# Attention layer and quantised FFN on 8 cores: loads of x and w1 started by ScalarE, the last projection block reordered, the first head pair's tiles loaded before the barrier

## The diff under test

Starting the loads of x and w1 passes from SyncE to ScalarE, in whose order they stand behind work that has already freed their buffers; SyncE keeps the stores. The w1 buffers become four of 1024 columns instead of two of 2048, and their sums are spread over blocks 1 to 6. Weights load before the constants that are needed late, Wv in two halves by output column, and the rest of the rotary tables after Wv. In the last block all K projections come ahead of V, and the steps that work out the softmax shift and the w1 scale stand among the last V products. Kp, Qp and one Vp move into memory that lives through both stages; K and Q of the first two head pairs and V of the first are loaded by SyncE before the barrier, the last four key tiles of V by themselves. The cast of Wo moves from the first stage to chunk 64 of the weight loads in the second, and VectorE's wait for the biases moves behind the first query block.

```diff
+        Kp = [mk(st_all, f"Kp{i}", [128, S], BF16) for i in range(2)]
+        Qp = [mk(st_all, f"Qp{i}", [128, 512], BF16) for i in range(2)]
+        Vp = [mk(st_all, "Vp0", [128, NKT, VW], BF16)]
+        DK = [SM["dK0"], SM["dK1"]]
+        DV = [SM["dV0"], SM["dV1"]]
...
         vst = [mk(st_A, f"vst{i}", [128, NP, 4, VW], BF16) for i in range(2)]
-        w1a = [mk(st_A, f"w1a{i}", [128, 2048]) for i in range(2)]
-        junk = mk(st_A, "junk", [128, 2048], BF16)
+        w1a = [mk(st_A, f"w1a{i}", [128, 1024]) for i in range(4)]
...
+        def v_unit(v):
+
+            tb, r = divmod(v, 8)
+            if tb == 0:
+                return tb, r % 4, r // 4
+            return tb, r // 2, r % 2
+
+        def kv_pair(e, b):
+            qb, m = divmod(b, NP)
+            e.dma_start(out=Kp[b % 2][:],
+                        in_=kscr[2 * m:2 * m + 2].rearrange(
+                            "h a f s -> (h a f) s")).then_inc(DK[b % 2], 16)
+            e.dma_start(out=Qp[b % 2][:],
+                        in_=qscr[2 * m:2 * m + 2, :, :,
+                                 qb * 512:(qb + 1) * 512].rearrange(
+                            "h a f s -> (h a f) s")).then_inc(DK[b % 2], 16)
+
...
+            def store_kq(n):
+                tb, kind, i = KQ[n]
+                scr = kscr if kind == "k" else qscr
+                e.wait_ge(SM["vKR"], n + 1)
+                for part in range(2):
+                    e.dma_start(
+                        out=scr[4 * i:4 * i + 4, part, :,
+                                tb * 512:(tb + 1) * 512],
+                        in_=kcs[n % 6][:, part, :],
+                    ).then_inc(KSEM[n % 6], 16)
+
+            def store_v(tb, m, sem):
+                e.dma_start(out=vscr[m, :, 4 * tb:4 * tb + 4, :],
+                            in_=vst[tb % 2][:, m, :, :]).then_inc(sem, 16)
...
-            e.wait_ge(SM["dWq"], 32)
-            e.dma_start(out=cos_s[:, 512:S], in_=cosT[:, 512:S]
-                        ).then_inc(SM["dCS"], 16)
-            e.dma_start(out=sin_s[:, 512:S], in_=sinT[:, 512:S]
-                        ).then_inc(SM["dCS"], 16)
-            for tb in range(NTB):
-                for i in range(4):
-                    t = 4 * (tb + 2) + i
-                    if t < NKT:
-                        e.wait_ge(SM["gZ"] if t >= 12 else SM["vZ"],
-                                  t - 11 if t >= 12 else t - 7)
-                        e.dma_start(out=xs[t % 8][:],
-                                    in_=x_tm[t * 128:(t + 1) * 128, :]
-                                    ).then_inc(XSEM[t % 8], 16)
-                for hf in range(2):
-                    ch = 2 * tb + hf
-                    if ch >= 2:
-                        e.wait_ge(SM["aW1"], ch - 1)
-                    e.dma_start(
-                        out=w1a[ch % 2][:],
-                        in_=w1T[(ch // 2) * 128:(ch // 2 + 1) * 128,
-                                (ch % 2) * 2048:(ch % 2 + 1) * 2048],
-                    ).then_inc(SM["dA0" if ch % 2 == 0 else "dA1"], 16)
...
-                for n in range(NKQ):
+            for n in range(4):
+                store_kq(n)
+            e.wait_ge(SM["dWv0"], 16)
+            load_rot(512, 2048, SM["dCS1"])
+            for n in range(4, 8):
+                store_kq(n)
+            e.wait_ge(SM["dWv1"], 16)
+            load_rot(2048, S, SM["dCS2"])
+            for tb in range(NTB - 1):
+                for n in range(8, NKQ):
                     if KQ[n][0] == tb:
-                        _, kind, i = KQ[n]
-                        scr = kscr if kind == "k" else qscr
-                        e.wait_ge(SM["vKR"], n + 1)
-                        for part in range(2):
-                            e.dma_start(
-                                out=scr[4 * i:4 * i + 4, part, :,
-                                        tb * 512:(tb + 1) * 512],
-                                in_=kcs[n % 6][:, part, :],
-                            ).then_inc(KSEM[n % 6], 16)
+                        store_kq(n)
                 e.wait_ge(SM["aVE"], 8 * (tb + 1))
                 for m in range(NP):
-                    e.dma_start(
-                        out=vscr[m, :, 4 * tb:4 * tb + 4, :],
-                        in_=vst[tb % 2][:, m, :, :],
-                    ).then_inc(SM["dVS0" if tb % 2 == 0 else "dVS1"], 16)
+                    store_v(tb, m, VSEM[tb % 2])
+            for n in range(NKQ - 4, NKQ):
+                store_kq(n)
             for i in range(6):
                 e.wait_ge(KSEM[i], 32 * len(range(i, NKQ, 6)))
-            e.wait_ge(SM["dVS0"], 16 * NP * (NTB // 2))
-            e.wait_ge(SM["dVS1"], 16 * NP * (NTB // 2))
+            kv_pair(e, 0)
+            e.wait_ge(VSEM[0], 16 * NP * 4)
+            e.wait_ge(VSEM[1], 16 * NP * 3)
+            e.dma_start(out=Vp[0][:, 0:NKT - 4, :],
+                        in_=vscr[0, :, 0:NKT - 4, :]).then_inc(DV[0], 16)
+            kv_pair(e, 1)
+            e.wait_ge(SM["aVE"], 8 * NTB)
+            store_v(NTB - 1, 0, SM["dVS7"])
+            for m in range(1, NP):
+                store_v(NTB - 1, m, VSEM[1])
+            e.wait_ge(SM["dVS7"], 16)
+            e.dma_start(out=Vp[0][:, NKT - 4:NKT, :],
+                        in_=vscr[0, :, NKT - 4:NKT, :]
+                        ).then_inc(SM["dV7"], 16)
+            e.wait_ge(VSEM[1], 16 * (NP * 3 + NP - 1))
 
         @block.gpsimd
         def _(e):
...
-            e.dma_start(out=eye_b[:], in_=eyef).then_inc(SM["dEYE"], 16)
+            e.dma_start(out=eye_b[:], in_=eyef).then_inc(SM["dEYB"], 16)
+            load_w(wkE, wk_b, SM["dWk"])
+            e.dma_start(out=hb_b[:], in_=hblk).then_inc(SM["dEYE"], 16)
+            load_w(wqE, wq_b, SM["dWq"])
+            for hf in range(2):
+                e.dma_start(
+                    out=wv_b[:, :, hf * 512:(hf + 1) * 512],
+                    in_=wvT[:, hf * 512:(hf + 1) * 512].rearrange(
+                        "(c p) f -> p c f", p=128)
+                ).then_inc(SM["dWv0" if hf == 0 else "dWv1"], 16)
             e.dma_start(out=eye_h[:], in_=eyef).then_inc(SM["dEYE"], 16)
-            e.dma_start(out=hb_b[:], in_=hblk).then_inc(SM["dEYE"], 16)
-            load_w(wkE, wk_b, SM["dWk"])
-            load_w(wqE, wq_b, SM["dWq"])
-            load_w(wvT, wv_b, SM["dWv"])
...
                                 ).then_inc(SM["gZ"], 1)
-                if t == 8:
-                    e.dma_start(out=woscr, in_=woT).then_inc(SM["dWOS"], 16)
-            e.wait_ge(SM["dWOS"], 16)
 
...
@@ -462,10 +501,31 @@
                 e.activation(dst[:, :, 128:192], src[:, :, 64:128], AF.Copy
                              ).then_inc(SM["aVE"], 1)
 
+            def load_x(t):
+                if t >= NKT:
+                    return
+                if t < 12:
+                    e.wait_ge(SM["vZ"], t - 7)
+                else:
+                    e.wait_ge(SM["gZ"], t - 11)
+                e.dma_start(out=xs[t % 8][:],
+                            in_=x_tm[t * 128:(t + 1) * 128, :]
+                            ).then_inc(XSEM[t % 8], 16)
+
+            def load_w1(ch):
+                if ch >= 32:
+                    return
+                if ch >= 4:
+                    e.wait_ge(SM["aW1"], ch - 3)
+                e.dma_start(
+                    out=w1a[ch % 4][:],
+                    in_=w1T[(ch // 4) * 128:(ch // 4 + 1) * 128,
+                            (ch % 4) * 1024:(ch % 4 + 1) * 1024],
+                ).then_inc(ASEM[ch % 4], 16)
+
             def w1abs(ch):
-                e.wait_ge(SM["dA0" if ch % 2 == 0 else "dA1"],
-                          16 * (ch // 2 + 1))
-                e.activation(junk[:], w1a[ch % 2][:], AF.Abs,
+                e.wait_ge(ASEM[ch % 4], 16 * (ch // 4 + 1))
+                e.activation(w1a[ch % 4][:], w1a[ch % 4][:], AF.Abs,
                              accum_out=w1sum[:, ch:ch + 1]
                              ).then_inc(SM["aW1"], 1)
...
                 evac_z(4 + i)
+                load_x(12 + i)
                 evac_v(2 * i + 1)
-                if i % 2 == 1:
-                    w1abs(i // 2)
-            n = 8
-            for tb in range(1, NTB):
+                if i == 1:
+                    rstd(8)
+            for ch in range(4):
+                load_w1(ch)
+            n, ch, fresh = 8, 0, 0
+            for tb in range(1, NTB - 1):
                 for i in range(4):
                     square(n)
                     n += 1
+                    for c in range(fresh, ch):
+                        load_w1(c + 4)
+                    fresh = ch
...
                     if tb < NQB:
                         square(n)
                         n += 1
                     rstd(4 * (tb + 1) + i + 1)
                     evac_z(4 * (tb + 1) + i)
+                    load_x(4 * (tb + 3) + i)
                     evac_v(8 * tb + 2 * i + 1)
-                    if i % 2 == 1:
-                        w1abs(2 * tb + i // 2)
```

(101 more changed lines are left out.)

2 lines of the change are left out of this document (removed), and 5 rows, old and new, of the table SEMS.

## What the kernel has to compute

```python
# x: (4, 4096, 1024), 16 heads of 64; w1: (4096, 1024), w2: (1024, 4096)
def attn(x):                                   # called on layernorm(x)
    q, k, v = x @ Wq.T, x @ Wk.T, x @ Wv.T
    q = q * cos - jnp.roll(q, 1, axis=-1) * sin        # rotary, k alike
    ...
    scores = jnp.einsum('bhqd,bhkd->bhqk', q, k) / math.sqrt(hd)
    ctx = jnp.einsum('bhqk,bhkd->bhqd', softmax(scores), v)
    return ctx @ Wo.T
def weight_quant(w):
    scale = 1.0 / jnp.clip(jnp.mean(jnp.abs(w)), 1e-05)
    return jnp.clip(jnp.round(w * scale), -1.0, 1.0) / scale
def bitlinear(x, w, b):
    return act_quant(rmsnorm(x)) @ weight_quant(w).T + b
x = x + attn(layernorm(x))
x = x + bitlinear(gelu(bitlinear(layernorm(x), w1, b1)), w2, b2)
```

## Baseline

| | us |
|---|---|
| time before, median of 3 runs | 2017.32 (2016.34 to 2023.71) |
| the profiled execution's own time | 2029.04 |
| its span, slowest of 8 cores (core 4) | 2027.5 (the eight: 1999.0 to 2027.5) |
| TensorE busy | 1702.7 (84%) |
| ScalarE busy | 1356.3 (67%) |
| VectorE busy | 1012.5 (50%) |

### Its profile

One profiled execution on the slowest core, in us unless ns is written; L12 is line 12 of the kernel. 1 busy time (PEld: TensorE's weight loads), 2 busy tenths in 40 slices (PEclk: granted clock), 3 DMA queues, 4 the chain that ended last, 5 costly groups with the idle time before them and its releaser, 6 DMA issues.

```text
span 2027.5 us, 32923 instructions; the slowest of 8 cores (1999.0 to 2027.5 us)
## 1 busy us (share of the span) xinstructions
PE 1702.7 (84%) x10298; PEld 702.2 (35%) x10298; DVE 1012.5 (50%) x1334; ACT 1356.3 (67%) x1484; POOL 220.9 (11%) x186
## 2 busy tenths in 40 slices
PE   4668789658888998999999898999998989977787
PEld 1224333223333333333333333333333333333443
DVE  6245433157999545435435535435544345266542
ACT  2334354759999878787787876778877767752432
POOL 2223351111112000000000000000000000000100
PEclk9789877779999999999999998999998999989888
DMA  9667665787788421122141111123322111030000
GB/s 209 188 175 213 217 200 173 250 268 253 248 266 264 164 76 56 55 66 66 55 149 55 66 56 65 56 66 103 134 77 66 55 65 46 21 94 0 21 11 21
DMA packets 70062, 237.70 MB, mean 117 GB/s; under 512 B 6480, under 2 KB 33232, under 8 KB 59216
## 3 DMA queue, kind: packets, MB, share of 16 engines
q1 hardware_dynamic: 47792, 162.09, 24.7%
q0 software_dynamic: 22112, 73.51, 12.7%
HBM read 208.40 MB, written 35.65 MB: 120 GB/s over the span
## 4 chain that ended last, share of the span: by engine, by line
PE 50%; ACT 14%; DVE 9%; SPq 9%; DMA 7%; issue 6%; DVEq 4%; POOL 1%; ACTq 1%; POOLq 0%
PE PS L861 11%; ACT Et L984 10%; PE PS L779 8%; PE PS L808 8%; PE PS L797 7%; PE PS L895 7%; SPq L275 6%; PE PS L551 2%; PE PS L832 2%; DMA h<-w2T 2%; DMA b2b<-b2r 2%; ACT h L957 1%; DMA wq_b<-wqE 1%; DVE hm L1113 1%; DVE q2s L1109 1%
## 5 line engine op out<-in xcount | busy, mean ns | idle before, releaser
L984 ACT ACTIVATE Et<-PS,negG 128x1024 bf16<-128x1024 f32 x1024 | 1067.8, 1136 | 285.2 <-PE PS L782 195.3
L779 PE MATMUL PS<-Qp,Kp 64*128 64x512 bf16 x1024 | 393.3, 387 | 92.9 <-ACT Et L984 63.2
L782 PE MATMUL PS<-Qp,Kp 64*128 64x512 bf16 x1024 | 398.9, 393 | 0.0
L797 PE MATMUL PS<-Et,Vp 64*128 64x512 bf16 x1024 | 318.4, 392 | 61.8 <-DVEq L1014 49.7
L800 PE MATMUL PS<-Et,Vp 64*128 64x512 bf16 x1024 | 321.3, 397 | 0.0
L811 PE MATMUL PS<-Et,Vp 64*128 64x512 bf16 x1024 | 314.8, 394 | 0.0
L808 PE MATMUL PS<-Et,Vp 64*128 64x512 bf16 x1024 | 310.3, 388 | 0.3
L861 PE MATMUL PS<-w1q,q1f 128*128 128x512 fp8e4 x1024 | 255.8, 388 | 21.3 <-DVE q1f L1159 21.3
L1165 DVE SCALAR_TENSOR_TENSOR h<-PS,c1o,b1b 128x512 f32<-128x512 f32 x128 | 96.0, 750 | 322.9 <-PE PS L861 321.7
L895 PE MATMUL PS<-w2q,q2f 128*128 128x512 fp8e4 x1024 | 242.5, 384 | 1.6 <-ACT q2f L999 1.6
L779 PEld LDWEIGHTS PS<-Qp,Kp 64*128 64x128 bf16 x1024 | 95.9, 94 | 380.2 <-issue 346.2
(11 more groups left out here) (132 smaller groups left out, 1871.0 us busy)
## 6 DMA issues: line engine op xcount, KB each, us to landing
Vp<-vscr SPq DMA_DIRECT2D x32, 1536.0 KB, 8.4
Kp<-kscr SPq DMA_DIRECT2D x32, 1024.0 KB, 5.9
h<-w2T POOLq DMA_DIRECT2D x64, 512.0 KB, 5.6
xs<-x_tm SPq DMA_DIRECT2D x32, 512.0 KB, 11.4
w1a<-w1T SPq DMA_DIRECT2D x16, 1024.0 KB, 14.9
h<-w1T POOLq DMA_DIRECT2D x32, 512.0 KB, 5.6
vscr<-vst SPq DMA_DIRECT2D x64, 192.0 KB, 3.5
kscr<-kcs SPq DMA_DIRECT2D x64, 128.0 KB
```

The source lines that it names most:

```text
L779: e.matmul(Sp[it % 2][:, 0:512], K[0:64, j * 128:(j + 1) * 128], Q[0:64, :], start=True, stop=True, tile_position=(0, 0), skip_group_check ...
L782: e.matmul(Sp[it % 2][:, 512:1024], K[64:128, j * 128:(j + 1) * 128], Q[64:128, :], start=True, stop=True, tile_position=(64, 0), skip_gro ...
L797: e.matmul(cA, vA(b % 2, j, slice(0, 64)), E[0:64, 0:512], start=(j == 0), stop=False, tile_position=(0, 0), skip_group_check=True)
L984: e.activation(Et[it % NE][:], Sp[it % 2], AF.Exp, bias=negG[:, m:m + 1], scale=SCALE).then_inc(SM["aEX"], 1)
```

## On the chip

The kernel now needs 0.6% less time.

The changed kernel takes 2009.68 us (median of 18 runs) against 2020.39 us of the kernel before (18 runs). The ratio is 0.994, with an interval from 0.9921 to 0.9958: 0.6% faster, about 12 us. The profiled execution took 2006.98 us; its eight spans run from 1987.2 to 2005.4 us. The profiled execution of before (2029.04) lies 9 us above its own median, so the two traces lie further apart than the two times.

What follows compares the result with a forecast made beforehand. The prediction took the first stage to be bound by TensorE, starved early by order. Its terms, 12 + 20 - 5 + 9 + 20 - 8 = 48 us, gave 1969 us, range 1945 to 1994.

Steps and rivals of the forecast that it cites:

- what starves it is order: First stage: TensorE idles because K and Q stores and next x loads stand on SyncE behind starts waiting for buffers.
- 12 at the start: Start of the first stage: 12 us gained with loads on ScalarE and Wv ahead of the rotary tables.
- 20 in the middle: Middle of the first stage: 20 us gained with loads on ScalarE and Wv ahead of the rotary tables.
- less 5: First stage: 5 us lost because ScalarE starts 56 loads between evictions that TensorE waits for.
- The join: Between projections and first scores: K and Q tiles land while V is still being projected, 9 us gained.
- closing the holes gives up no speed: First stage: TensorE's granted clock is no higher in idle stretches (0.67, 0.79, 0.76) than in the steady stretch (0.81).
- the cast at its new place: First query block: the cast of Wo, 23.9 us to land, stands ahead of weight loads; 8 us charged.
- Four buffers and slack on VectorE hide most of it: First query block: the reason why the cast's 23.9 us to land was charged at only 8 us.
- The biases: First head pair: without VectorE's 36.8 us wait for biases, its context copy is no longer late; 20 us gained.

## Review

### Why the prediction was wrong

The direction was right. The size was not: 48 us forecast, about 12 measured, and 2009.68 us lies above the range.

**The main cause: the cast of Wo (f32 to bf16, from HBM to HBM, started by GpSimd) cost the same where it went as where it came from.** The prediction charged it 8 us at its new place, among the weight chunks of the first query block, and gave the first stage nothing for losing it. The runs show about 20 us at either place; all stage times here are means of the eight cores in one profiled execution. With the kernel before altered only in that the cast leaves the first stage (for the new place, in eight pieces) and that VectorE's bias wait moves, which acts later, the first score tile's exp starts at 335.4 us instead of 354.6, the mean of three kernels with the old first stage. With the changed kernel altered only in that the cast returns, it starts at 349.6 instead of 329.4. At its new place the cast stretches tiles 193 to 256 of the 256 in the first query block from 69.5 to 92.0 us. So the changed kernel and the one with the cast put back take the same time within their intervals, 0.994 and 0.9923 of before.

**Step that failed first: "what starves it is order".** The prediction read the idle TensorE of the first stage as SyncE's loads standing behind waits for buffers, and gave the new order of loads 27 us (12 at the start, 20 in the middle, less 5). In the kernel before, the cast is issued at 93.0 us and takes 23.9 us. Meanwhile SyncE is held from 101.2 to 115.5 us in the starts of two x loads, and starts the load of w1 only at 116.7. From 120 to 130 us every compute engine stands still while the DMA engines are full (busy times of the kernel before):

```profile
120.00:130.00 10.00, 0.00 (x0) 0.00 (x0) 0.00 (x0) 0.00 (x0) 0.00 (x0) 0.64 1.01 317
```

ScalarE then waits 19.8 us for w1, and TensorE 16.4 us behind ScalarE (waits of the kernel before, 100 to 140 us):

```profile
ACT junk L468 <- DMA w1a<-w1T: 19.8, 1, 19.8
...
PE PS L538 <- ACT ksq L448: 16.4, 1, 16.4
```

In that stretch all engines idle at a DMA share of 1.01, so it is transfers that they wait for; the average of 0.67 over 40 us, from which the forecast was made, hides it. That the cast is behind it, and not SyncE's order, is shown by the kernel before with the cast taken out: with SyncE's order as it was, its last projection ends at 318.5 us instead of 337.4, the mean of the three kernels with the old first stage. The rest of the change to the first stage (loads on ScalarE, Wv ahead, K first) is worth 10 to 11 us there in place of the 27: with the cast left in the stage the last projection ends at 327.6 instead of 337.4, and with the cast gone from both at 307.5 instead of 318.5. The join then takes 5 of them back, so that at the first score tile 5 us are left (349.6 instead of 354.6) in place of 36 forecast for start, middle and join, no more than executions differ by. The Trainium skill, "DMA: Bandwidth & Descriptors", section "Issuing engines are not separate DMA queues", says that transfers run on the same 16 DMA engines whichever engine starts them, so that more starters only save starting time; the 10 to 11 us that the whole new order brought do not speak against it, though no run moved the starters alone.

The prediction's remark that closing the holes gives up no speed held: up to the last projection the granted clock is 0.93 in the changed kernel and 0.89 to 0.91 in the three kernels with the old first stage, and TensorE is busy for 235 us in that stage instead of 241 to 245 (means of the cores).

**The term mis-sized: the cast at its new place, 8 us forecast, 22.5 measured.** "Four buffers and slack on VectorE hide most of it" failed. The chunk loads stand behind the cast on GpSimd's queue; one transfer of 27.4 us leaves VectorE waiting 16.3 us for a chunk, then TensorE 21.7 us for the context copy behind it in VectorE's order. With the same bytes in eight pieces between the chunk loads tiles 193 to 256 take 76.0 us, 6.5 more than before the change, and the kernel 1988.75 us (0.9847). That is about the price the prediction gave, for another kernel than the one it was given, and this time lies in its range. The Trainium skill, same page, "Two DMAs through the same engine are not ordered", says that within one queue of one DMA engine descriptors start in order; it agrees that the chunk started 0.5 us behind the cast was there for VectorE at 545.1 us, after the cast had landed at 540.4.

**The join, 9 us forecast, 5 lost.** The prediction let the first K and Q tiles land while V is still being projected. TensorE no longer waits for them, but for the barrier: on core 4 the early loads start only at 319.5 us, the last projection ends at 315 and the first score starts at 338.15. SyncE holds the barrier, since the last V stores stand behind the early loads, and those behind the landing of the last K stores. From the last projection to the first score TensorE has 19.9 us instead of 15.0 (means of the cores). With the early loads taken out it has 15.3, the first exp starts 4 us earlier, and the kernel takes the same 0.994.

**The biases, 20 us forecast, 19 measured, with half of the reason.** Tiles 1 to 64 fell from 86.7 to 67.8 us. With VectorE's wait moved alone in the kernel before they take 81.9; with the bias transfers also started one head pair later, 67.6. The 2.5 MB of biases delayed the first weight chunks, and the prediction saw only the wait: ahead of its first context copy VectorE waits 50.0 us in all for chunks with the wait moved alone, and 28.2 with the transfers moved too (the slowest core of each). With this part alone the kernel before runs at 0.9945, as fast as with the whole change.

A smaller hole at the start of the changed kernel, 16.2 us of TensorE before its first norm product, is due to one semaphore that counts two constants, of which the one not needed lands at 52 us. It mostly hides another wait: with a semaphore for each the first exp starts 3.3 us earlier.

What stays open: the stage times up to tile 256 add up to a gain of some 21 us, and the ratio gives 12. The profiled execution of before was 9 us above its median, which is part of it; the rest is not explained. The query blocks after the first take 1368.8 us from tile 257 to the end in the changed kernel's trace and 1365.0 in that of before (means of the cores); single executions of other kernels here lie between 1364.2 and 1369.6, so it can't be told from chance. The cast in pieces in the first stage, and a better order of the V stores at the barrier, were not tried.

### What to carry to other kernels

A large transfer that is moved has two prices, and both have to be read: what its old place gets back, and what then stands behind it in the queue it joins. Here cutting it into eight pieces between the loads behind it took the second price from 22.5 us to 6.5. Before an idle stretch is put down to the order of issue, look at it in stretches of 10 us: where all engines idled while the DMA share was near 1, taking a transfer out brought 19 us and a new order of the loads 10 to 11, and the share averaged over 40 us hid it.

### What the runs showed of the hardware

The cast from HBM to HBM (4 MB read, 2 MB written) kept the DMA engines as busy as other loads at a much lower rate: from 100 to 110 us of the kernel before, while it ran, the share is 1.02 at 116 GB/s, against 1.01 at 317 GB/s from 120 to 130 us, after it had landed. The profile counts the cast by its 2 MB written; by the 4 MB read it ran at some 175 GB/s over its 23.9 us, an estimate from these numbers. Starting a transfer was itself slow while the engines were full: in the first of these stretches a single start of an x load held SyncE for 10.26 us, and in the second one of a Q store for 9.50, where a later x load took 0.41 (chain of waits of the kernel before). All eight cores show such a store start, of 8.7 to 9.7 us, beginning between 115 and 122 us:

```profile
101.23 10.26 SPq L257
...
120.69 9.50 SPq L275
...
155.41 0.41 SPq L257
```
